# A gated attention and FFN block: whole x tiles, reordered transposes, normalised rows on GpSimd alone

### What is the reference?

```python
x = x + tanh(g_xattn[0]) * matmul(fake_quant(_layernorm(x)), fake_quant(ctx))
# FFN: w[o, i] = lut4[o, code(o, i)], code from 4 bit planes
x = x + tanh(g_ffn[0]) * (einsum('bsi,oi->bso', _layernorm(x), w_l) + bias)
```

### What does the change do?

- x is loaded in whole tiles of 128 x 2,048, four loads with one semaphore each, and not in halves; x_stats handles a whole tile.
- TensorE: all eight q1_fill (transposes of quantised x) stand before or among the first pieces of chunk 0; w_fill(0) stands before chunk 1; the transposes of units 2 and 3 and their subtractions stand later behind pieces of chunks 2 and 3; r_subtract comes earlier.
- GpSimd makes all the normalised rows (n_rows), at other places among its leaves; ScalarE makes none.
- ScalarE: the first squares of tiles 2 and 3 precede the copies of the transposed rows; root(4) precedes w_high(3), root(5) precedes w_high(4).
- VectorE: the additions of x1 chunks stand elsewhere among the selects.

```diff
-POOL_ROWS = (1, 3, 5, 7)
-ROWS_AFTER = {(5, 7): (1,), (6, 3): (3,), (7, 2): (5,), (7, 4): (7,)}
+ROWS_AFTER = {(5, 3): (0, 1), (5, 4): (2, 3), (6, 5): (4, 5), (6, 6): (6, 7)}
...
             for t in range(NT):
-                for h in range(2):
-                    half = slice(h * UI, (h + 1) * UI)
-                    sp.dma_start(xs[:, t, half], x_v[t][:, half]).then_inc(x_in[t][h], 16)
+                sp.dma_start(xs[:, t], x_v[t]).then_inc(x_in[t], 16)
...
             q1_copy(1)
+            scale(1)
             ctx_scale(0, 0)
-            scale(1)
             q1_copy(2)
+            root(3, slice(2, 4))
             q1_copy(3)
-            root(3, slice(2, 4))
...
-            for j in range(PIECES):
-                ctx_scale(1, j)
+            ctx_scale(1, 0)
+            ctx_scale(1, 1)
+            ctx_scale(1, 2)
+            w_high(0)
+            ctx_scale(1, 3)
+            w_low(0)
             ctx_scale(2, 0)
             ctx_scale(2, 1)
-            w_high(0)
+            w_high(1)
             ctx_scale(2, 2)
-            w_low(0)
+            w_low(1)
             ctx_scale(2, 3)
-            w_high(1)
             ctx_scale(3, 0)
-            w_low(1)
             ctx_scale(3, 1)
             x1_square(0, 0)
+            ctx_scale(3, 2)
             x1_square(1, 0)
-            ctx_scale(3, 2)
+            ctx_scale(3, 3)
             w_high(2)
-            ctx_scale(3, 3)
-            w_low(2)
             x1_square(0, 1)
             x1_square(1, 1)
+            w_low(2)
+            root(4, slice(0, 2))
             w_high(3)
+            x1_square(2, 0)
             w_low(3)
-            root(4, slice(0, 2))
-            n_rows(0)
+            x1_square(3, 0)
             n_high(0)
-            n_rows(2)
             n_high(1)
             n_low(0)
...
             n_low(3)
-            x1_square(2, 0)
-            x1_square(3, 0)
             x1_square(2, 1)
             x1_square(3, 1)
+            root(5, slice(2, 4))
             w_high(4)
-            root(5, slice(2, 4))
             w_low(4)
-            n_rows(4)
-            n_rows(6)
...
             normal_q1(3, slice(2, 4))
-            some(15)
+            some(12)
             x1_chunk(0)
-            some(6)
+            some(5)
             x1_chunk(1, PAIRS[0])
...
-            some(3)
+            some(5)
             x1_chunk(1, PAIRS[1])
-            some(6)
+            some(4)
             x1_chunk(2, PAIRS[0])
             some(8)
             x1_chunk(3, PAIRS[0])
...
             x1_chunk(2, PAIRS[1])
-            some(5)
+            some(6)
             x1_chunk(3, PAIRS[1])
             mean_n(PAIRS[1])
-            some(1)
+            some(3)
             normal_n(5, PAIRS[1], lambda: some(1))
...
-            q1_fill(0)
-            q1_fill(1)
-            x1_piece(0, 0, (0,))
-            q1_fill(2)
-            q1_fill(3)
-            x1_piece(0, 0, (1,))
+            for n in range(4):
+                q1_fill(n)
+            x1_piece(0, 0, p0)
             row_sums(p0)
             q1_fill(4)
             q1_fill(5)
+            q1_fill(6)
             x1_piece(0, 1, p0)
-            x1_piece(0, 0, (2,))
-            x1_piece(0, 1, (2,))
-            q1_fill(6)
             q1_fill(7)
-            x1_piece(0, 0, (3,))
-            x1_piece(0, 1, (3,))
+            x1_piece(0, 0, p1)
+            x1_piece(0, 1, p1)
             row_sums(p1)
             x1_piece(0, 2, p0)
+            r_subtract()
             x1_piece(0, 2, p1)
-            r_subtract()
...
```

More of the change, by code:

```diff
@@ L201, in build @@
         qw_in = [sem(f"qw_in{g}") for g in range(2)]
-        x_in = [[sem(f"x_in{t}_{h}") for h in range(2)] for t in range(NT)]
+        x_in = [sem(f"x_in{t}") for t in range(NT)]
         ctx_in = [sem(f"ctx_in{j}") for j in range(PIECES)]
@@ L220, in build @@
         shift_ready = sem("shift_ready")
-        n_scaled = [sem("n_scaled_act"), sem("n_scaled_pool")]
+        n_scaled = sem("n_scaled")
         b0_ready, masks_made = sem("b0_ready"), sem("masks_made")
@@ L374, in n_rows @@
                 G.tensor_scalar(row_slot(n), xs[:, t, u * UI:(u + 1) * UI], lnx[:, 0, t:t + 1], lnx[:, 1, t:t + 1],
-                                ALU.mult, ALU.add).then_inc(n_scaled[1], 1)
+                                ALU.mult, ALU.add).then_inc(n_scaled, 1)
             def out_add(o):
@@ L506, in x1_copy @@
                 A.activation(x1T[:, o // 2, o % 2], acc[:, Y_BANKS + o % 2], ACT.Identity, bias=ro[:, 1, o:o + 1]).then_inc(x1_out, 1)
[L508 to L521, removed]
             def n_high(n):
@@ L752, in units, with x_stats @@
                         bit0(1 + BIT0_AFTER.index(n))
-            def x_stats(t, h):
-                dve.wait_ge(x_in[t][h], 16)
-                for j in range(2 * h, 2 * h + 2):
+            def x_stats(t):
+                dve.wait_ge(x_in[t], 16)
+                for j in range(4):
                     a = step(V.bn_stats(st1[:, t, j], xs[:, t, j * NC:(j + 1) * NC]))
-                if h == 1:
-                    after(a)
-                    step(V.bn_aggr(mv1[:, t], st1[:, t].rearrange("p a n -> p (a n)")))
+                after(a)
+                step(V.bn_aggr(mv1[:, t], st1[:, t].rearrange("p a n -> p (a n)")))
             def root_of(n, t, between=lambda: None):
@@ L819, in _ @@
             tanh_used()
-            x_stats(0, 0)
-            x_stats(0, 1)
+            x_stats(0)
             normal_q1(1, slice(0, 1))
-            x_stats(1, 0)
-            x_stats(1, 1)
+            x_stats(1)
             normal_q1(2, slice(1, 2))
-            x_stats(2, 0)
             some(1)
-            x_stats(2, 1)
-            x_stats(3, 0)
-            x_stats(3, 1)
+            x_stats(2)
+            x_stats(3)
             normal_q1(3, slice(2, 4))
-            some(15)
+            some(12)
             x1_chunk(0)
-            some(6)
+            some(5)
             x1_chunk(1, PAIRS[0])
@@ L915, in n_fill @@
             def n_fill(n):
-                by = n in POOL_ROWS
-                pe.wait_ge(n_scaled[by], sum((m in POOL_ROWS) == by for m in range(n + 1)))
+                pe.wait_ge(n_scaled, n + 1)
                 if n == 1:
@@ L1041, in _ @@
             q1_fill(5)
+            q1_fill(6)
             x1_piece(0, 1, p0)
-            x1_piece(0, 0, (2,))
-            x1_piece(0, 1, (2,))
-            q1_fill(6)
             q1_fill(7)
-            x1_piece(0, 0, (3,))
-            x1_piece(0, 1, (3,))
+            x1_piece(0, 0, p1)
+            x1_piece(0, 1, p1)
             row_sums(p1)
             x1_piece(0, 2, p0)
+            r_subtract()
             x1_piece(0, 2, p1)
-            r_subtract()
             x1_piece(0, 3, p0)
             x1_piece(0, 3, p1)
-            for j in range(PIECES):
-                x1_piece(1, j, p0)
             w_fill(0)
+            x1_piece(1, 0, p0)
+            x1_piece(1, 1, p0)
+            w_subtract(0)
+            x1_piece(1, 2, p0)
+            x1_piece(1, 3, p0)
+            w_fill(1)
             x1_piece(1, 0, p1)
             x1_piece(1, 1, p1)
-            w_subtract(0)
+            w_subtract(1)
             x1_piece(1, 2, p1)
             x1_piece(1, 3, p1)
[L1063 to L1068, removed]
+            for j in range(PIECES):
+                x1_piece(2, j, p0)
             x1_piece(3, 0, p0)
@@ L1073, in _ @@
             x1_piece(2, 1, p1)
-            w_subtract(2)
             x1_piece(3, 2, p0)
             x1_piece(3, 3, p0)
-            w_fill(3)
+            w_subtract(2)
             x1_piece(2, 2, p1)
             x1_piece(2, 3, p1)
+            w_fill(3)
+            x1_piece(3, 0, p1)
             w_subtract(3)
-            x1_piece(3, 0, p1)
             x1_piece(3, 1, p1)
```

### What does the profiler show before the change?

The page is one execution under the profiler, slowest core; times in us unless marked ns, Lnnn a source line. Parts: engine busy times, 40 slices in busy tenths (PEclk is TensorE's granted clock), DMA queues, the critical chain, the costliest instruction groups (busy, mean ns, idle before and its releaser), DMA issues.

```text
span 246.7 us, 3177 instructions; the slowest of 8 cores (242.0 to 246.7 us)
## 1 busy us (share of the span) xinstructions
PE 198.8 (81%) x1121; PEld 114.4 (46%) x1121; DVE 201.2 (82%) x313; ACT 142.3 (58%) x138; POOL 157.4 (64%) x145
## 2 busy tenths in 40 slices
PE   0024768899999999877967499999999959858994
PEld 0021434444454554545855298745554524425441
DVE  4986999869989995951899946879999999999901
ACT  8448485696888953669643733575737337261230
POOL 8691199940899781960559149899397885974000
PEclk9999989999999999997995899999999999997999
DMA  4999997699999200000000100100001100011011
GB/s 73 248 290 295 373 273 247 165 244 310 320 333 317 72 3 0 3 0 3 0 0 0 45 0 3 43 11 32 4 0 43 43 1 3 0 43 43 3 43 43
DMA packets 14083, 24.45 MB, mean 99 GB/s; under 512 B 2800, under 2 KB 3824, under 8 KB 14064
## 3 DMA queue, kind: packets, MB, share of 16 engines
q1 hardware_dynamic: 14064, 24.19, 32.3%
HBM read 22.09 MB, written 2.10 MB: 98 GB/s over the span
## 4 chain that ended last, share of the span: by engine, by line
PE 45%; DVE 24%; ACT 9%; issue 9%; DMA 6%; POOL 4%; SPq 2%; ACTq 0%; DVEq 0%; POOLq 0%
PE acc L982 21%; DVE leaf L727 15%; DMA xs<-x 6%; PE tp L905 4%; POOL leaf L340 3%; ACT area L529 3%; DVE mk L706 2%; PE acc L1012 2%; PE acc L1013 2%; PE acc L1014 2%; DVE st L757 2%; PE tp L931 2%; ACT unread L473 2%; PE acc L931 2%; PE acc L994 1%
## 5 line engine op out<-in xcount | busy, mean ns | idle before, releaser
L340 POOL TENSOR_SCALAR leaf<-b,lutd,lut 128x1024 f32<-128x1024 uint8 x113 | 133.9, 1196 | 51.2 <-DVE leaf L727 27.6
L727 DVE COPY_PREDICATED leaf<-mk,leaf 128x1024 f32<-128x1024 uint8 (+1 forms) x119 | 142.4, 1242 | 9.6 <-POOL leaf L340 6.4
L982 PE MATMUL acc<-area,q_area 128*128 128x512 f16 x256 | 63.4, 394 | 5.2 <-ACT area L462 4.1
L982 PEld LDWEIGHTS acc<-area,q_area 128*128 128x128 f16 x256 | 25.4, 100 | 35.8 <-issue 4.8
L462 ACT ACTIVATE area<-area,par,der 128x2048 uint8<-128x2048 f32 x16 | 33.2, 2090 | 4.7 <-DMA area<-ctx 4.7
L478 ACT ACTIVATE area<-tp 128x1024 f16<-128x1024 f32 (+1 forms) x9 | 8.4, 929 | 30.3 <-PE tp L905 30.3
L1012 PE MATMUL acc<-area 128*128 128x512 f16 x64 | 24.5, 383 | 0.7 <-ACT area L482 0.7
L1013 PE MATMUL acc<-area 128*128 128x512 f16 x64 | 24.5, 383 | 0.0
L1014 PE MATMUL acc<-area 128*128 128x512 f16 x64 | 24.5, 382 | 0.0
L905 PE MATMUL tp<-ident,leaf 128*128 128x128 f32 x128 | 17.9, 283 | 7.7 <-DVE leaf L727 6.8
L420 ACT ACTIVATE leaf<-b,lut,lutd 128x1024 f32<-128x1024 uint8 x15 | 17.8, 1232 | 5.3 <-DVE b L693 2.8
(11 more groups left out here) (120 smaller groups left out, 264.4 us busy)
## 6 DMA issues: line engine op xcount, KB each, us to landing
area<-ctx SPq DMA_DIRECT2D x16, 1024.0 KB, 11.6
xs<-x SPq DMA_DIRECT2D x8, 512.0 KB, 13.0
out<-q_area SPq DMA_DIRECT2D x8, 256.0 KB, 2.0
qw<-planes SPq DMA_DIRECT2D x4, 256.0 KB, 8.3
lut<-lut SPq DMA_DIRECT2D x1, 64.0 KB, 3.8
par<-par SPq DMA_DIRECT2D x1, 3.0 KB, 2.9
bia<-bias SPq DMA_DIRECT2D x1, 4.0 KB, 15.4
```

Of the source, the lines that this page charges most:

```text
L340: G.tensor_scalar(leaf[:, i] if i else first_leaf(n), b0_bytes(n), lutd[:, n // 2, i:i + 1], lut[:, n // 2, 2 * i:2 * i + 1], ALU.mult, AL ...
L727: V.copy_predicated(L[dst][:, part], mk_bytes[:, bit - 1, part], L[src][:, part]).then_inc(selected, 1)
L982: last = T.matmul(bank(c, t), q1T[:, t, k], q2[:, c % 2, k], start=k == 0, stop=k == KT - 1)
```

### How long did it take before?

| what | value |
|---|---|
| median of 3 runs | 247.79 us (247.59 to 248.27) |
| the profiled execution: its time, its span | 248.46 us, 246.7 us |
| busy: TensorE, VectorE, ScalarE, GpSimd | 198.8, 201.2, 142.3, 157.4 us |
| selects on VectorE | 142.4 us in 119, 1,242 ns each |
| leaves on GpSimd | 133.9 us in 113, 1,196 ns each |
| DMA share 50 to 75 us, 75 to 100 us | 1.00, 0.26 |
| VectorE busy 100 to 125 us, 175 to 200 us | 15.74 of 25, 24.62 of 25 us |

### What was expected?

VectorE was taken to set the end, its selects running without a gap worth naming from about 160 us. The second FFN group's gain of about 6 us, not the sum of three waits, was carried to the end: 241.5 us, 237.0 to 247.0.

### Did it help?

New time over old: 0.969, so faster.

| | before | after |
|---|---|---|
| median | 248.03 us (4 runs, 247.59 to 248.88) | 240.50 us (4 runs, 239.77 to 241.21) |
| ratio after / before | | 0.969, 95% interval 0.9645 to 0.9739 |
| span of the slowest core in the profile | 246.7 us | 239.1 us |
| spans of all cores | 242.0 to 246.7 us | 234.5 to 239.1 us |

What follows compares the result with a forecast made beforehand.

Steps and rivals of the forecast that it cites:

- The gain is that of the second FFN group, not the sum of the waits: TensorE's second FFN group begins near 135.5 instead of 141.63 us; that about 6 us is the gain, not VectorE's three waits summed.
- the 5 us that were forecast: On VectorE, some 5 us of the 8.38 us wait for the squares of tiles 2 and 3 vanish.
- Unit 8's wait was to grow: VectorE reaches unit 8 early and waits longer there for its first leaf than the 3.42 us before; no size given.
- The start is near neutral: At the start, whole tiles delay statistics perhaps half a microsecond; earlier x transposes save TensorE about 3 us, within the rows' 5 us.
- Normalised rows about 5 us earlier, FFN start about 110 us: Root 4 ahead of unit 3's copies and three fewer selects bring rows 0 to 3 forward; FFN start 113.13 becomes about 110 us.
- The predicted loss behind it: Row transposes lose some of the 5 us: two squares of about 1.7 us precede ScalarE's first copy; one engine makes all rows.
- Row 5 no longer waits 2.11 us; the second group near 135.5 us: On TensorE, n_fill(5) no longer waits 2.11 us for a row behind GpSimd's leaves; the second FFN group begins near 135.5 us.
- The unchanged select stage carries it to the end: VectorE's selects, gapless from about 160 us on, pass the second FFN group's gain of about 6 us to the end.
- The forecast of 6 us: Total gain, taken as the second FFN group's earlier start on TensorE: 141.63 - 135.5, about 6 us.
- Whole tiles delay statistics by half a microsecond: At the start, loading x in whole tiles delays its statistics by perhaps half a microsecond.
- The forecast's 3 us for the order of the transposes on TensorE: Earlier x transposes at the start save TensorE about 3 us, counted as part of the 5 us for the rows.
- The way to the other side: GpSimd, blocked by row 3, starves VectorE in unit 5; squares hold first copies; second group 2 us later, about 250 us; slower 0.13.

### Why was the prediction right, and where its terms were off?

The prediction was 241.5 us, from 247.8 us, and the time is 240.5 us. The mechanism holds: the gain is that of the second group of FFN matmuls. Its terms were mis-sized, and that the total came so close is in part luck.

**The main cause.** The second group of FFN matmuls (tiles 2 and 3) starts 10.3 us earlier, at 129.5 and not 139.8 us (medians over the eight cores). Unit 5's transpose stands behind that start, unit 8's first leaf needs the buffer it frees, and from there VectorE runs its selects; from the group's start to the last select it took 91.7 us before and 93.2 us after. Two parts set this start. The early part, whole x tiles together with the new order in chunk 0, put alone on the kernel before, gave a ratio of 0.982, with the second group at 136.4 us. Taking just it out of the changed kernel left 0.988, with the second group at 134.6 us. The rest is the late part: squares and roots that stand earlier on ScalarE, and rows that GpSimd makes alone. With the squares and roots alone put back the ratio was 0.986, with the rows alone put back 0.990, where the whole change has 0.969. Neither half of the late part pays without the other: with the squares and roots put back the second group starts at 136.0 us, with the rows put back at 137.2 us, about where it starts without any of the late part (136.4 us). With the weight transposes alone put back in the old order it started only 0.2 us later. The new places of the x1 additions among the selects were undone by no run alone. Chunk 3's last addition for tiles 0 and 1 begins 0.7 us later with the early part alone than in the changed kernel, so up to that point they bring no more than that.

**"The gain is that of the second FFN group, not the sum of the waits": right.** With the early part alone all of VectorE's waits were still there (2.52, 8.36 and 4.18 us), and the kernel was 1.8% faster all the same. VectorE's wait of 8.38 us for the squares fell to 3.21 us in the changed kernel, about the 5 us that were forecast. Unit 8's wait was to grow; it went from 3.42 to 2.77 us.

**"The start is near neutral": wrong.** The forecast took the new order at the start for a part of the 5 us by which the rows come earlier, and the rest from the root and the selects. Put alone on the kernel before, the start brings 1.8 of the 3.1%.

**"Normalised rows about 5 us earlier, FFN start about 110 us": too small.** The first row on GpSimd begins 7.8 us earlier (90.60 against 98.38, medians): 5.5 us because chunk 3 of tiles 0 and 1 is added earlier, 2.3 us because the root no longer waits behind unit 3's copies. The predicted loss behind it is there, 1.7 us: the first group starts 6.1 us earlier. In the profiled slowest core that is 106.50 us.

**"Row 5 no longer waits 2.11 us; the second group near 135.5 us": right in kind, too small in size.** Added up, 110 us and the old 28.50 us between the groups less 2.11 us give 136.4 us; for the other 0.9 us the forecast named nothing. From the first group to the second it took 27.1 us and takes 22.7 us (medians). On seven of the eight cores before, TensorE waited twice in that stretch: 1.0 us for row 4, made on ScalarE, which the forecast did not count, and 2.4 us for row 5, made on GpSimd. In the changed kernel it waits there for neither on any core. TensorE on one of the seven, core 0 of the kernel before:

```profile
123.78 1.16 PE L931 MATMUL acc<-ident,q_area 128*128 128x128 f32 x8 [1.01 <-ACT q_area L520]
...
130.00 1.16 PE L931 MATMUL tp<-ident,q_area 128*128 128x128 f32 x8 [2.44 <-POOL q_area L374]
```

On the slowest cores, from which the forecast was made, it took 28.50 us and takes 24.36 us. There the 2.11 us are gone, and the rest goes with the granted clock: before, the transposes of row 5 and the next (129.71 and 133.55 us) took 1.72 and 1.94 us for eight at a low granted clock (0.67 from 127 to 136 us), after 1.04 and 1.14 us (1.00 from 117 to 125 us).

**"The unchanged select stage carries it to the end": not quite.** From the second group's start to unit 9's mask it was 18.6 us on every core before and is 20.2 to 20.3 us on seven of the eight after, since those matmuls now begin at TensorE's lower clock (the last section). And on the slowest core 14.9 us stand between the last select and the end (224.19 to 239.1), 13.4 us before (233.28 to 246.7). Over the eight cores the median of that stretch is the same, 13.4 us after and 13.5 before; why it is longer on three cores of the changed kernel is open. So of 10.3 us, 8.75 arrive at the last select and 7.5 in the time. The forecast of 6 us came close because a gain that was taken too small met a loss that was not seen: that is luck.

**"Whole tiles delay statistics by half a microsecond": wrong in its sign.** VectorE had waited 1.85 us for the first half of x's third tile; with whole tiles it begins that tile's statistics at 20.67 us without a wait. VectorE in the kernel before and in the changed one:

```profile
21.38 1.29 DVE L757 BATCH_NORM_STATS2 st<-xs 128x6 f32<-128x512 f32 x2 [1.85 <-DMA xs<-x]
22.59 0.94 DVE L706 TENSOR_TENSOR mk<-qw,mk 128x768 int32<-128x768 int32 x1
```
```profile
19.68 0.95 DVE L686 TENSOR_TENSOR mk<-qw,mk 128x768 int32<-128x768 int32 x1
20.67 2.47 DVE L737 BATCH_NORM_STATS2 st<-xs 128x6 f32<-128x512 f32 x4
...
23.36 2.41 DVE L737 BATCH_NORM_STATS2 st<-xs 128x6 f32<-128x512 f32 x4
```

The first select begins 1.5 us earlier, and with the halves put back it began 1.55 us later again. The loads are not all of it: the first unit's mask (0.95 us), which stood behind the first half of the third tile, now stands ahead of that tile and fills part of the old wait. The run with the halves put that back too, so the two are not separated. The Trainium skill, in "DMA: Bandwidth & Descriptors", section "Bandwidth", advises transfers of at least 1 MiB; a tile here is 1,024 KB and a half 512 KB. That section measured transfers that GpSimd issued; here SyncE issues them. The traces agree in direction, 291, 349 and 322 GB/s in the second to fourth fortieth of the span against 248, 290 and 295, but no run separates the size of a transfer from the number of issues ahead of it. The forecast's 3 us for the order of the transposes on TensorE were well sized: 4.9 us at chunk 0 less 1.6 us for the tiles.

**The way to the other side** was that GpSimd, held by row 3, starves VectorE in unit 5, and that the two early squares hold the first copies. GpSimd did wait for TensorE, 0.85 us for row 2 and 1.42 us for row 3, but VectorE's selects of unit 5 ran without a wait for a leaf. The squares ended at 95.28 us and the first copy began at 95.18 us, while TensorE's transpose for it began at 93.65 us: they cost at most half a microsecond there. With the rows back on ScalarE and at their old places on GpSimd, and the squares left early, the danger was real: the first group started 6.2 us later than in the changed kernel.

### What carries over to other kernels?

Look for the event after which the rest has a fixed length, here the start of one group of matmuls 92 us ahead of the last select, and count a change by what it does to that event, not by the idle time that it removes on the busiest engine. A wait that stays can simply move: the start of the chain, some 70 us ahead of the wait that caught the eye, gave about half of the gain here (1.8 of 3.1% put in alone, 1.9 of 3.1% lost when taken out). And parts of a schedule that share an in-order engine are to be judged together: squares ahead of the copies paid here only together with the rows' leaving that engine.

### What did the runs show of the hardware?

TensorE's granted clock at the start of the second FFN group differs between the two kernels. These rows are of six microseconds ahead of that start and four behind it, first of a core of the kernel before, then of a core of the changed kernel (window and its length; busy time and instructions of TensorE, its weight loads, VectorE, ScalarE and GpSimd; granted clock, DMA share, GB/s):

```profile
133.50:139.50 6.00, 2.88 (x18) 1.41 (x16) 5.93 (x6) 4.79 (x5) 2.88 (x3) 1.00 0.15 46
139.50:143.50 4.00, 4.00 (x37) 3.73 (x38) 3.90 (x4) 0.22 (x1) 0.16 (x1) 1.00 0.00 0
```
```profile
123.23:129.23 6.00, 2.89 (x17) 1.41 (x16) 5.86 (x6) 4.79 (x5) 5.74 (x5) 1.00 0.17 46
129.23:133.23 4.00, 4.00 (x22) 2.96 (x23) 3.97 (x4) 0.00 (x0) 0.00 (x0) 0.57 0.00 0
```

In these six microseconds TensorE did the same in both, 2.88 and 2.89 us of work, at a granted clock of 1.00. Then it ran at 1.00 on all eight cores before and at 0.57 to 0.58 in the mean of the four microseconds on seven of eight after, which is mostly the lower of its two levels, 1.2 GHz; the matmuls took 0.42 us each there and 0.27 us at the higher. It cost 1.6 us: in all eight kernels the stretch from the group's start to unit 9's mask was 18.6 us on every core that began at 1.00 and 20.2 to 20.3 us on every core that began at the lower clock.

What decided it is open. Further back the two kernels do differ: from fourteen to ten microseconds ahead of the start TensorE was busy for 1.6 to 1.9 us of the four before and for all four after. But with the weight transposes put back in the old order all eight cores were busy for all four there, and four of them began at 1.00 and four at the lower clock.
